# A vision tower with four experts: weights split once per expert, and loads reordered at the start and between the phases

### Which function is being tuned?

```python
h = patches(x) @ W.T + b                                   # 768 -> 192
h = h + attention(layernorm(h))                            # over the 12 heads of one token
xt = layernorm(h).reshape(-1, 192)
expert = argmax(softmax(xt @ gate_w + gate_b - gate_center))
y = gelu(xt @ w1[expert] + b1[expert]) @ w2[expert] + b2[expert]   # 192 -> 768 -> 192
out = h + y
```

### What does the change do?

- `prepare`: the gate, its bias column and the embedding weights are loaded first, then the patches of two tiles; eleven other small loads and the attention weights are issued by ScalarE. The fold of the gate into the embedding starts when its own three loads are in; the fold into the output weights has its own PSUM bank.
- `attend`: in three of the first steps VectorE splits W1 of the four experts (mask and subtract, once each). SyncE stores both parts in DRAM, and stores W2, b1 and b2 of each expert there as one row per partition. The regions are padded from the counts of the group before the last (4 x 1280 rows rather than 4 x 384), and GpSimd waits for that ahead of the last group's scatter. After the table only the first tile's weights are loaded.
- `experts`: each tile loads the two parts of W1 as they are (128 x 2 x 2 x 768 f32) and one W2 row (128 x 1350 f32) with b1 and b2 in it. Contraction rows are cut in 128 and 64; the 64 lie twice in one operand of 128, against the high part of x above and the low part below. Five matmuls make a column block.

```diff
+UP_JOBS = ((0, 0, 0), (1, 0, 0), (0, 0, 1), (0, 1, 0), (1, 1, 0))
...
+    SPLIT_IN = {4: (0, 1), 6: (2,), 7: (3,)}
...
+                for e in range(E):
+                    sp.wait_ge(w_low, e + 1)
+                    sp.dma_start(dram["w1_part"][e, :, 0], w1_high[e % 2][:]).then_inc(w_stored, 16)
+                    sp.dma_start(dram["w1_part"][e, :, 1], c["w1"][e % 2][:]).then_inc(w_stored, 16)
+                    if e + 2 < E:
+                        sp.wait_ge(w_stored, 32 * (e + 1))
+                        load_raw(sp, c, a, e % 2, e + 2)
...
-                sp.wait_ge(table_done, 3)
+                sp.wait_ge(fill_set, 1)
                 for e in range(E):
-                    row = sp.value_load(fill_i[0:1, e:e + 1], min_val=0, max_val=ALL_ROWS - TILE)
-                    sp.dma_start(dram["rows"][bass.ds(row, TILE), :].rearrange("(p i) d -> p i d", p=128),
-                                 pad[:]).then_inc(padded, 16)
-                for j in range(2):
-                    expert = expert_of(sp, c, j)
-                    load_w1(sp, c, a, j, expert)
-                    load_w2(sp, c, a, j, expert)
-                sp.wait_ge(padded, 16 * (SPARE + E))
+                    row = sp.value_load(fill_i[0:1, e:e + 1], min_val=0, max_val=SPARE_ROW - FILL)
+                    sp.dma_start(dram["rows"][bass.ds(row, FILL), :].rearrange("(p i) d -> p i d", p=128),
+                                 pad[:, 0:1, :].broadcast_to([128, FILL // 128, ROW])).then_inc(padded, 16)
+                sp.wait_ge(w_stored, 32 * E)
+                sp.wait_ge(w2_stored, 48 * E)
+                sp.wait_ge(table_done, 2)
+                expert = expert_of(sp, c, 0)
+                load_part(sp, c, dram, 0, expert)
+                load_w2(sp, c, dram, 0, expert)
...
+                    for e in SPLIT_IN.get(u, ()) if isinstance(i, int) and i == 0 else ():
+                        low, high = c["w1"][e % 2], w1_high[e % 2]
+                        dve.wait_ge(c["w1_loaded"][e % 2], 48 * (e // 2 + 1))
+                        nc.vector.tensor_scalar(high[:].bitcast(I32), low[:].bitcast(I32), UPPER, None,
+                                                ALU.bitwise_and).then_inc(w_high, 1)
+                        dve.wait_ge(w_high, e + 1)
+                        nc.vector.tensor_tensor(low[:], low[:], high[:], ALU.subtract).then_inc(w_low, 1)
...
-                        wait(sp, w_low, by_tile, passed)
-                        load_w1(sp, c, a, u, expert)
+                        wait(sp, up_done, sp.snap(i * (2 * KH) + (1 + u) * KH), passed)
+                        load_part(sp, c, dram, u, expert)
                         wait(sp, down_done, by_slot, passed)
-                        load_w2(sp, c, a, u, expert)
+                        load_w2(sp, c, dram, u, expert)
...
-                        jobs = [(k, wp, xp) for k in range(ND) for wp, xp in HIGH_LOW]
-                        for n, (k, wp, xp) in enumerate(jobs):
+                        for n, (wp, k, xp) in enumerate(UP_JOBS):
                             mm = nc.tensor.matmul(p_h[(KH * u + m) % 4][:, 0:TILE],
-                                                  w1_part[u][wp][:, k, m * 128:(m + 1) * 128], xn_part[u][xp][:, k, :],
-                                                  start=n == 0, stop=n == len(jobs) - 1)
+                                                  w1_part[u][:, wp, k, m * 128:(m + 1) * 128], xn_part[u][xp][:, k, :],
+                                                  start=n == 0, stop=n == len(UP_JOBS) - 1)
```

More of the change, by code:

```diff
@@ L55 @@
 GROUPS = N // GTOK
+FIRST = 2 * 128
 STEPS = 2 * GT
@@ L65 @@
 SPARE = TILES - LEAST_TILES
+FILL = GTOK + TILE
 SPARE_ROW = E * REGION
@@ L71 @@
 UPPER = -4096
-HIGH_LOW = ((0, 0), (0, 1), (1, 0))
+KB = D - 128
+UP_JOBS = ((0, 0, 0), (1, 0, 0), (0, 0, 1), (0, 1, 0), (1, 1, 0))
+W2_ROW = KH * D + KH + D
 def wait(engine, sem, value, passed=None):
@@ L109, in prepare @@
         p_mean = ctx.enter_context(nc.psum_tensor("p_mean", [KD, 512], F32))
+        p_fold_o = ctx.enter_context(nc.psum_tensor("p_fold_o", [128, 512], F32))
+        folded_o = sem("p_folded_o")
         p_fold = ctx.enter_context(nc.psum_tensor("p_fold", [128, 512], F32))
+        fold_loaded, patch_loaded = sem("p_fold_loaded"), sem("p_patch_loaded")
         loaded, ones_set, mean_set, means, gate_less, rep_set, scaled = (
@@ L128, in _ @@
[L128 to L141, removed]
+                sp.dma_start(gate[:], a["gate_w"].rearrange("(k p) e -> p k e", k=ND)).then_inc(fold_loaded, 16)
@@ new lines, in _ @@
+                sp.dma_start(bcol[:], a["tok_b_col"]).then_inc(fold_loaded, 16)
+                sp.dma_start(w_nat[:], a["tok_W"].rearrange("(k p) i -> p k i", k=ND)).then_inc(fold_loaded, 16)
+                sp.dma_start(c["x_sb"][0][:, :, 0:FIRST], a["xT"][:, :, 0:FIRST].rearrange("k p n -> p k n"))\
+                    .then_inc(c["x_first"], 16)
+                sp.dma_start(c["WT"][:, :, 0:D], a["tok_WT"].rearrange("(k p) h -> p k h", k=KI)).then_inc(patch_loaded, 16)
+                sp.dma_start(c["bias"][:, 0:D], a["tok_b"].partition_broadcast(128)).then_inc(patch_loaded, 16)
@@ L143, in _ @@
+                for k in range(KI):
+                    sp.dma_start(c["x_sb"][0][:, k, FIRST:GTOK], a["xT"][k, :, FIRST:GTOK]).then_inc(c["x_loaded"][0], 16)
+                for e in range(2):
+                    load_raw(sp, c, a, e, e)
+                load_patches(sp, c, a, 1, GTOK)
             @block.gpsimd
@@ L187, in _ @@
                 at = KI * E
+                nc.vector.tensor_copy(c["bias"][:, D:DG], p_fold[:, at:at + E]).then_inc(made, 1)
+                dve.wait_ge(folded_o, 1)
                 nc.vector.tensor_copy(c["WoT"][:, :, D:DG],
-                                      p_fold[:, at:at + 2 * E].rearrange("p (k e) -> p k e", k=2)).then_inc(made, 1)
-                at += 2 * E
-                nc.vector.tensor_copy(c["bias"][:, D:DG], p_fold[:, at:at + E]).then_inc(made, 1)
+                                      p_fold_o[:, 0:2 * E].rearrange("p (k e) -> p k e", k=2)).then_inc(made, 1)
             @block.scalar
             def _(act):
+                w_out = a["W_out"].rearrange("(k p) i -> p k i", k=ND)
+                for i, name in enumerate(("lambda_q1", "lambda_k1", "lambda_q2", "lambda_k2")):
+                    act.dma_start(lam[:, i, :], a[name].partition_broadcast(128)).then_inc(loaded, 16)
+                act.dma_start(wo_nat[:, :, 0:D], w_out).then_inc(loaded, 16)
+                act.dma_start(wo_nat[:, :, D:2 * DA], w_out[:, :, DA:D]).then_inc(loaded, 16)
+                act.dma_start(c["WoT"][:, 0, 0:D], a["W_outT"][0:DA, :]).then_inc(loaded, 16)
+                for half in range(2):
+                    act.dma_start(c["WoT"][half * DB:(half + 1) * DB, 1, 0:D], a["W_outT"][DA:D, :]).then_inc(loaded, 16)
+                act.dma_start(gbias[:, 0, :], a["gate_b"].partition_broadcast(128)).then_inc(loaded, 16)
+                act.dma_start(gbias[:, 1, :], a["gate_center"].partition_broadcast(128)).then_inc(loaded, 16)
+                act.dma_start(c["WqkvT"][:], a["W_attnT"].rearrange("(k p) f -> p k f", k=ND)).then_inc(loaded, 16)
                 act.wait_ge(lam_step, 3)
@@ L206, in _, with fold @@
                 pe.wait_ge(rep_set, 1)
-                pe.wait_ge(scaled, 2)
[L209 to L215, removed]
+                def fold(out, jobs):
+                    for j, (w, at, m) in enumerate(jobs):
+                        for k in range(ND):
+                            mm = nc.tensor.matmul(out[0:m, j * E:(j + 1) * E], w[:, k, at:at + m], gate0[:, k, :],
+                                                  start=k == 0, stop=k == ND - 1)
+                    return mm
+                fold(p_fold, [(w_nat, i * 128, 128) for i in range(KI)] + [(brep, 0, 128)]).then_inc(folded, 1)
+                pe.wait_ge(scaled, 2)
+                fold(p_fold_o, [(wo_nat, i * DA, DA) for i in range(2)]).then_inc(folded_o, 1)
+                pe.wait_ge(patch_loaded, 32)
 def load_patches(sp, c, a, half, row):
@@ L281, in attend @@
         number = sb("number_f", [128, GT])
+        w1_high = [sb(f"w1_high{i}", [128, 2, HID]) for i in range(2)]
         pad = sb("pad", [128, SLOTS, ROW])
@@ L334, in attend @@
             sem(n) for n in ("pad_set", "iota_set", "table_step", "table_done", "padded"))
+        fill_set = sem("fill_set")
+        w_high, w_low, w_stored, w2_stored = (sem(n) for n in ("w_high", "w_low", "w_stored", "w2_stored"))
         (eps_h_done, rstd_h_done, gate_step, gate_done, top_e, tied_done, first_done, chosen_f, chosen_done, rank_done,
@@ L372, in _ @@
                                  .rearrange("(p i) d -> p i d", p=128), pad[:]).then_inc(padded, 16)
+                for e in range(E):
[5 more added lines that the diff above has]
+                        load_raw(sp, c, a, e % 2, e + 2)
+                for e in range(E):
+                    row = dram["w2"][e]
```

(73 more changed lines are left out.)

53 lines of the change are left out of this document (20 added, 33 removed).

### Where does the old version spend its time?

How to read it: one execution, slowest core, us unless ns; L and a number is a source line. 1 busy time by engine, 2 the same in 40 slices (tenths; PEclk the granted TensorE clock), 3 DMA queues, 4 the chain that set the end, 5 groups by cost and what they waited for, 6 DMA issues and landing times. The chain is left out here.

```text
span 1350.1 us, 23080 instructions
## 1 busy us (share of the span) xinstructions
PE 1188.5 (88%) x7356; PEld 1088.8 (81%) x7356; DVE 1050.5 (78%) x1508; ACT 563.2 (42%) x1516; POOL 939.2 (70%) x848
## 2 busy tenths in 40 slices
PE   4899899999999999999989860799999999999996
PEld 4678778788788887878878650799999999999995
DVE  0799999999999999999999941666666666665662
ACT  1344444444444444444444430434343434344432
POOL 0366888989989889889888894355555555555552
PEclk9999999999999999999999995799999999999998
DMA  7202202022022020220200005345454545454540
GB/s 253 82 2 83 81 17 97 17 92 97 13 98 91 17 97 19 92 95 13 98 13 13 15 16 161 91 117 149 118 163 115 163 116 163 121 155 129 150 138 6
DMA packets 77578, 120.30 MB, mean 89 GB/s; under 512 B 14078, under 2 KB 50794, under 8 KB 77504
## 3 DMA queue, kind: packets, MB, share of 16 engines
q1 hardware_dynamic: 67616, 99.82, 24.3%
q0 software_dynamic: 9888, 19.54, 4.1%
HBM read 97.68 MB, written 22.62 MB: 89 GB/s over the span
## 5 line engine op out<-in xcount | busy, mean ns | idle before, releaser
L706 POOL TENSOR_TENSOR at_av_prod<-at_weight,at_qv 128x1536 f32<-128x1536 f32 x196 | 438.5, 2259 | 70.4 <-PE at_p_yT L453 69.4
L529 DVE TENSOR_TENSOR at_qk_prod<-at_qv,at_p_k 128x2304 f32<-128x2304 f32 x98 | 249.9, 2550 | 9.5 <-ACT at_qv L508 3.9
L571 DVE TENSOR_REDUCE at_score<-at_qk_prod 128x288 f32<-128x2304 f32 x98 | 249.3, 2544 | 0.0
L987 PE MATMUL experts_p_he<-experts_xn_part,experts_w_part 96*128 96x384 f32 x1296 | 239.0, 341 | 3.1 <-DVE experts_xn_part L926 3.1
L999 PE MATMUL experts_p_oe<-w,experts_hT 128*128 128x192 f32 x1296 | 225.7, 329 | 13.0 <-DVE experts_y_out L938 13.0
L987 PEld LDWEIGHTS experts_p_he<-experts_xn_part,experts_w_part 96*128 96x128 f32 x1296 | 228.4, 190 | 3.5 <-issue 3.5
L999 PEld LDWEIGHTS experts_p_oe<-w,experts_hT 128*128 128x128 f32 x1296 | 208.9, 190 | 23.1 <-DVE experts_y_out L938 23.1
L399 PE MATMUL at_p_h<-WT,x_sb 128*128 128x196 f32 x1176 | 214.7, 333 | 2.1 <-DVE at_h_sb L543 1.4
L958 ACT ACTIVATE experts_hT<-experts_p_he,b 128x384 f32<-128x384 f32 x216 | 125.5, 581 | 216.4 <-PE experts_p_he L987 216.4
L453 PE MATMUL at_p_yT<-ident,at_av_prod 128*128 128x128 f32 x1764 | 211.0, 274 | 4.2 <-POOL at_av_prod L706 4.2
L887 POOL DMA_INDIRECT out<-experts_y_out,experts_token x108 | 109.9, 1017 | 141.6 <-DVE experts_y_out L938 120.2
(11 more groups left out here) (122 smaller groups left out, 1514.8 us busy)
## 6 DMA issues: line engine op xcount, KB each, us to landing
w<-w SPq DMA_DIRECT2D x72, 576.0 KB, 4.5
x_sb<-xT SPq DMA_DIRECT2D x84, 448.0 KB, 6.0
experts_x_in<-rows SPq DMA_DIRECT2D x36, 295.5 KB, 3.1
b<-b SPq DMA_DIRECT2D x36, 96.0 KB, 3.8
rows<-at_pad SPq DMA_DIRECT2D x7, 295.5 KB, 3.5
out<-experts_y_out,experts_token POOLq DMA_INDIRECT x108, 4.0
rows<-at_rows,at_slot POOLq DMA_INDIRECT x98, 2.6
w_nat<-tok_W SPq DMA_DIRECT2D x1, 576.0 KB, 4.5
```

The costliest lines, as they stand in the source:

```text
L529: nc.vector.tensor_tensor(qk_prod[:].rearrange("p (h k f) -> p h k f", h=HEADS, k=HEADS), q.broadcast_to([128, HEADS, HEADS, DV]), k.broad ...
L571: nc.vector.reduce_sum(score[t.parity][:, t.two * HEADS:(t.two + 1) * HEADS] .rearrange("p h k s -> p (h k s)"), qk_prod[:].rearrange("p ( ...
L706: last = nc.gpsimd.tensor_tensor(piece.rearrange("p (k h d) -> p k h d", k=HEADS, h=h1 - h0), w[:, :, h0:h1].broadcast_to(shape), v.unsque ...
L987: mm = nc.tensor.matmul(p_h[(KH * u + m) % 4][:, 0:TILE], w1_part[u][wp][:, k, m * 128:(m + 1) * 128], xn_part[u][xp][:, k, :], start=n == ...
```

### What were the times without the change?

| what | value |
|---|---|
| median of 3 runs | 1353.68 us (1352.85 to 1357.36) |
| the profiled execution's own time | 1352.18 us |
| its span | 1350.1 us |
| TensorE busy | 1188.5 us, 88% |
| VectorE busy | 1050.5 us, 78% |
| GpSimd busy | 939.2 us, 70% |
| VectorE busy from 200 to 600 us (attention) | 388.77 of 400 us |
| VectorE busy from 880 to 1080 us (experts) | 126.79 of 200 us |

### What happened to the run time?

Faster: a run takes 4.0% less time than it did.

The changed kernel takes 1300.21 us (median of 4 runs, 1298.87 to 1302.2) against 1354.38 us for the kernel before (4 runs on the same chip): a ratio of 0.9599, 95% interval 0.9577 to 0.962. The forecast was 1303 us, 1286 to 1323.

The account below looks back on a forecast made before the run. The prediction took TensorE to bound the experts and VectorE attention. Gains of 39.5 + 5 + 11 + 0 = 55 us, less 4 us kept back for new waits, gave 1303 us, range 1286 to 1323 us.

Parts of the forecast that it names:

- the 4 us kept back: Whole kernel: 4 us taken off the summed gain of 55 us, as allowance for new waits.
- The matmul count: Experts' up product: five instead of six matmuls per column block removes 216 at 0.183 us, gaining 39.5 us.
- The down product's wait: Experts: the 11.0 us of waits for VectorE's results shrink as W1's split leaves VectorE, gaining 5 us.
- The phase change: Attention to experts: earlier padding, one tile's weights ahead and no W1 split bring the first up product 11 us earlier.
- The start: Kernel start: an earlier fold gains about 8 us, W1's splits on VectorE in attention cost 8 us; even.
- The loads as a limit: Experts: transfers reaching only 221 GB/s make a tile 13.4 us, no gain there; with VectorE waiting, 1367 us; slower 0.05.

### Why was the prediction right or wrong?

The total was right (1303 us forecast, 1300.21 measured), but of its four terms only one had the right size; two errors of about 13 and 8 us to the one side and one of about 18 us to the other cancelled, and the 4 us kept back covered the rest. That the sum came out is luck.

The main cause of the measured gain: the experts phase lost 61.24 us, from its first up product to the end, and it consists of two parts. 216 fewer matmuls on a TensorE that is busy without a break are worth 38.0 us: with a sixth matmul put back into the changed kernel that stretch grew by 37.98 us. The other 23.3 us are a wait that went away: the kernel before made the down product wait for VectorE in every tile. An expert tile takes 13.43 us in the kernel before, 12.77 with the sixth matmul put back and 11.73 in the changed kernel.

**The matmul count: 39.5 us forecast, 38.0 measured.** The mechanism and the size were right. The pace of 0.183 us came from busy time, which for TensorE has modelled ends; the chain of waits gives 5.22 us for 30, 0.174 us each, and 216 x 0.174 = 37.6.

**The down product's wait: 5 us forecast, 23.3 measured.** The step that failed is "the down product's 11.0 us of waits should shrink; I count 5 us". It read the wait from the matmuls, whose modelled ends cover part of a stall. The weight loads of the same product had waited 19.8 us in the same 400 us of the kernel before (900 to 1300 us, 30 tiles), 0.66 us a tile, or 24 us in 36 tiles; that was the size to take.

```profile
L999 PEld LDWEIGHTS experts_p_oe<-w,experts_hT 128*128 128x128 f32 x1080 | 174.0, 190 | 19.8 <-DVE experts_y_out L938 19.8
```

The Trainium skill, page "Perfetto Trace Analysis", section "Tensor Engine Instruction (MATMUL, LD_WEIGHTS)", says that TensorE's reported end is computed and not observed; 11.0 against 19.8 us for one and the same wait fits that. The step also named only the work of the split as the cause. The kernel before had a loop: down product done, W2 and the biases of a later tile issued, the bias landed, W1 split, VectorE free to add up the next down product. In the kernel before, giving W1 a semaphore of its own, so that its split no longer waited for the bias, took 21.98 us off the experts; leaving the split's work out of the loop, with that wait in place, took 23.69 us off. Either is enough, and the change does both. Beside the kernel before on their own chip these two runs took 19.27 and 20.13 us less in all, so the size of this part is known to a few us.

**The phase change: 11 us gain forecast, 2.1 us loss measured.** The step that failed is the claim that TensorE's idle time there was padding and weights ahead of the first tile, which the change would move out of the way. What the first tile waited for is the last scatter and what follows it. The stretch has four pieces, in us; the landing is when the scatter's semaphore is raised:

| kernel | last choice to the last scatter's issue | issue to landing | landing to the next phase | phase to first up product | sum |
|---|---|---|---|---|---|
| before | 9.98 | 4.9 | 8.6 | 12.85 | 36.35 |
| changed | 14.15 | 3.1 | 8.6 | 12.61 | 38.45 |
| changed, padding put back behind the last count | 9.97 | 7.3 | 8.6 | 12.61 | 38.48 |
| the same, with the first tile's weights behind the rows as well | 9.98 | 2.8 | 8.6 | 12.06 | 33.41 |
| changed, ScalarE waits for the scatters and not GpSimd | 15.17 | 2.7 | 6.6 | 13.19 | 37.63 |

In the changed kernel the loss is in the first piece: the early padding is 4 MB instead of 1.2, GpSimd waits for it ahead of the last group's scatter, and that wait took 4.19 us, more than the landing gained (4.9 to 3.1 us). Bytes in the DMA engines act on the landing: the weights, issued 2.7 us ahead of the last scatter, made it 7.3 us instead of 2.8. So loading the weights early, which I had counted as a gain, cost 5 us in that pair of runs. The third piece does not depend on the bytes. In the fourth, the split of W1 in front of the first x (2.7 us) went away for a gain of 0.24 us: in the kernel before it ran from 848.40 to 851.13 us, in part beside the transposes of x (848.53 to 850.04 us), and VectorE now takes up the first rows 4.55 us after the start of the phase, where it was 3.52. The shortest of these stretches is 2.9 us below the kernel before, so none of these moves had 11 us to give. That kernel, with the weights behind the rows, took 1292.57 us, a ratio of 0.9542 to the kernel before against 0.9599 for the change.

**The start: even forecast, 7.6 us lost.** I had set 8 us of an earlier fold against 8 us of VectorE's splits. The first embedding began 4.28 us earlier and not 8 (24.88 to 20.60 us), because the fold into the output weights still waits for all the loads that ScalarE issues, which were in at 17.46 us; the second embedding took 4.28 us (2.26 in the kernel before), and the fourth tile was only 2.2 us ahead (its bias added at 35.20 us instead of 37.39). The first two splits then ran before the first product of queries and keys, which began at 40.80 us, in the kernel before at 40.78. The third cost 2.7 us, and the fourth 5.2 us, as the same two instructions took 2.20 + 3.00 us instead of 0.95 + 1.76 beside GpSimd's product of weights and values. From then on attention runs 7.6 us late to its end. In the changed kernel with the padding put back, the last choice came at 820.54 us, against 816.63 us in the kernel before with W1's own semaphore on the same chip, so there the loss was about 4 us. In that run, and in those with the sixth matmul and with the weights behind the rows, the second embedding took 2.26 us and not 4.28, with the same instructions up to there; so 2 us of the 7.6 are not found in every execution, and why is open.

**The loads as a limit: did not come true.** The forecast gave 246 GB/s at a share of 0.85 and feared a limit of 221. The trace shows 250 GB/s at 0.76, with TensorE never waiting, and with the sixth matmul put back the share fell to 0.68.

Sum of the four, by the two traces: -38.0 - 23.3 + 2.1 + 7.6 = -51.6 us, and the spans differ by 51.5.

### What carries over to other kernels?

Size a wait of TensorE by its weight loads and by the chain of waits, not by the idle time ahead of its matmuls, and where engine, load and engine release each other in a ring, look for the one link that is cheapest to cut: here a second semaphore gave about 20 us without any of the rest. Before moving loads out of a gap, find what the next stage waits for last: bytes issued early in the same DMA engines as that last transfer lengthen the gap (7.3 us to land instead of 2.8). An optimization that moves work from a stage with a spare engine (VectorE at 63% in the experts) to one that this engine bounds (97% in attention) pays for it there: two of the four splits ran in idle time at the start, the other two cost 2.7 and 5.2 us.

### What did the runs show of the hardware that was not expected?

- From the last scatter's landing to the next phase it is 8.6 us in every one of the seven runs in which GpSimd waits for the scatters, whether the landing took 2.7 or 7.3 us, and 6.6 us where ScalarE waits. In the changed kernel the DMA engines stand still from about 841 us, and the phase begins at 850.31 us. 2.0 us of the 8.6 are GpSimd's own waits, by the one run without them; what fills the other 6.6 was not found.
- The last scatter of 128 rows landed 2.8 us after its issue with no weights beside it, and 7.3 us after it when 2.3 MB of weights had been issued 2.7 us ahead.
- One and the same split of W1 took VectorE 0.95 + 1.76 us alone and 2.20 + 3.00 us beside a GpSimd product of two SBUF tiles, which itself took 5.18 us instead of 4.47. The Trainium skill, page "SBUF — State Buffer", section "Who interferes with whom", says that a VectorE instruction with two SBUF inputs contends with a GpSimd instruction that reads SBUF, and that one in a 2-port mode does too. The trace agrees for the subtraction, 3.00 us against 1.76; which mode the mask ran in, no run here shows.
